# Centring in half tiles between the chain and the squares' sum, and constants sent after the fifth weight part

## What was changed

Each tile's centring is cut into two operations of 16 of the 32 channel chunks. One half stands in each step from tile 8 to tile 23, after the chain and ahead of the squares' sum; before, a whole one stood in every second step, behind the sum. SyncE sends the three constants when the fifth of the eight weight parts has landed, not the seventh, and GpSimd sends the first part of the rotary tables ahead of tile 3 of X and not behind it.

```diff
         def sync_program(e):
-            e.wait_ge(d_wk[WP - 2], 16)
+            e.wait_ge(d_wk[WP // 2], 16)
             e.dma_start(out=ident_f32[:], in_=ident[:, :]).then_inc(d_c32, 16)
             e.dma_start(out=g_kvaB[:], in_=g_kva[None, :].broadcast_to((128, KVR))).then_inc(d_c32, 16)
             e.dma_start(out=gsT[:], in_=gs[:, :]).then_inc(d_c32, 16)
...
+            tables(0)
             for it in range(NP0, TSB):
...
                 if it == NP0:
-                    tables(0)
                     e.dma_start(out=ident_bf[:], in_=ident[:, :]).then_inc(d_const, 16)
...
-            def centre(k):
+            def centre(k, part):
 
                 e.wait_ge(s_krp, k + 1)
-                e.tensor_tensor(Xv[:, k, :, :], Xv[:, k, :, :],
-                                mrB[:, k * 128:(k + 1) * 128][:, None, :].broadcast_to((128, DC, 128)),
+                c = slice(part * DC // 2, (part + 1) * DC // 2)
+                e.tensor_tensor(Xv[:, k, c, :], Xv[:, k, c, :],
+                                mrB[:, k * 128:(k + 1) * 128][:, None, :].broadcast_to((128, DC // 2, 128)),
                                 ALU.add).then_inc(v_cen, 1)
...
             for it in range(TSB):
                 chain(it)
+                if TSO <= it < 3 * TSO:
+                    centre((it - TSO) // 2, it % 2)
                 if 1 <= it < TSB - 2:
                     square_sums(it + 2)
-                if it >= TSO and it % 2 == 0 and it < 3 * TSO:
-                    centre((it - TSO) // 2)
...
-                    e.wait_ge(v_cen, TSO)
+                    e.wait_ge(v_cen, 2 * TSO)
```

## The program it belongs to

```python
xn  = layernorm(x)                              # no weight, eps 1e-5
q   = rmsnorm(xn @ w_qa, g_qa) @ w_qb           # 32 heads, 128 plain + 64 rotary
kv  = xn @ w_kva                                # 512 + 64
k, v = split(rmsnorm(kv[..., :512], g_kva) @ w_kvb)
k_rope = rope(kv[..., 512:])                    # shared by all heads
attn = softmax(concat(q, rope) @ concat(k, k_rope).T * 192**-0.5) @ v
out = x + attn @ w_o + xn @ ((U * S) @ V.T).T
```

## Where the time went without the edit

| | |
|---|---|
| time, median of 3 runs (lowest to highest) | 3359.24 us (3239.72 to 3595.66) |
| time of the profiled execution, its span | 3234.69 us, 3233.2 us |
| busy over the span: PE, ACT, DVE | 97%, 53%, 54% |
| from 0 to 80 us: PE, DVE busy; granted clock; transfers | 37.69 us, 9.19 us; 0.94; 153 GB/s |
| from 110 to 200 us: PE, DVE busy; granted clock | 89.58 us, 71.04 us; 1.00 |
| from 200 to 300 us: PE, DVE busy; granted clock | 88.05 us, 79.80 us; 0.97 |
| from 300 to 400 us: PE, DVE busy; granted clock | 96.90 us, 66.59 us; 0.98 |
| issues: X by whole tiles, X by chunks, w_kva | 1024 KB, 256 KB, 576 KB each |

### One profiled run, no edit

The page is one execution under the profiler, slowest core; times in us unless marked ns, Lnnn a source line. Parts: engine busy times, 40 slices in busy tenths (PEclk is TensorE's granted clock), DMA queues, the critical chain, the costliest instruction groups (busy, mean ns, idle before and its releaser), DMA issues.

```text
span 3233.2 us, 58881 instructions; the slowest of 8 cores (3219.7 to 3233.2 us)
## 1 busy us (share of the span) xinstructions
PE 3134.3 (97%) x20506; PEld 1530.8 (47%) x20825; DVE 1753.6 (54%) x2308; ACT 1707.4 (53%) x1988; POOL 144.9 (4%) x201
## 2 busy tenths in 40 slices
PE   4998999999999999999999999999999989999999
PEld 3776744444444444444444444444444434444444
DVE  1778611237777776766776776776777671000100
ACT  1544400057877777777777778778777770000000
POOL 2000000000000000000000000000000000000000
PEclk9999999999999999999999999999999999999999
DMA  9555654421220220230221212212202165777652
GB/s 153 93 104 95 118 80 77 67 21 16 32 24 13 32 28 13 24 35 13 24 27 21 24 19 29 24 16 32 24 13 30 30 157 111 142 141 142 146 127 59
DMA packets 166394, 191.97 MB, mean 59 GB/s; under 512 B 105568, under 2 KB 127328, under 8 KB 157408
## 3 DMA queue, kind: packets, MB, share of 16 engines
q0 software_dynamic: 133840, 130.17, 29.0%
q1 hardware_dynamic: 32272, 58.02, 6.1%
HBM read 285.29 MB, written 24.64 MB: 96 GB/s over the span
## 4 chain that ended last, share of the span: by engine, by line
PE 90%; issue 3%; DVE 3%; ACT 2%; DMA 2%; POOL 0%; DVEq 0%; SPq 0%; ACTq 0%; POOLq 0%
PE sps L925 14%; PE sps L1108 14%; PE avps L953 13%; PE fps L864 9%; PE sps L936 8%; PE fps L1029 8%; PE fps L986 7%; PE fps L998 5%; PE sps L1116 3%; PE fps L1010 3%; ACT sqx L688 2%; DMA w_kva_bf<-w_kva 1%; DVE X L486 1%; PE sps L796 1%; PE sps L795 1%
## 5 line engine op out<-in xcount | busy, mean ns | idle before, releaser
L779 ACT ACTIVATE PT<-sps,grow 128x1024 bf16<-128x1024 f32 x1024 | 1097.2, 1110 | 445.2 <-PE sps L936 314.4
L554 DVE TENSOR_TENSOR acc<-acc,PT 128x1024 f32<-128x1024 f32 x896 | 1096.8, 1224 | 433.1 <-ACT PT L779 410.5
L953 PE MATMUL avps<-PT,V1h 128*128 128x512 bf16 x1859 | 565.7, 379 | 11.8 <-ACT PT L779 0.3
L925 PE MATMUL sps<-qnopeT,knopeT 128*128 128x512 bf16 x2046 | 543.8, 378 | 12.5 <-ACT PT L779 11.6
L1029 PEld LDWEIGHTS fps<-wkvb,k_cnT 128*128 128x128 bf16 x4096 | 250.4, 98 | 164.0 <-issue 105.2
L925 PEld LDWEIGHTS sps<-qnopeT,knopeT 128*128 128x128 bf16 x2048 | 186.3, 97 | 284.1 <-issue 99.7
L658 DVE TENSOR_TENSOR stage<-sps,xres 128x512 f32<-128x512 f32 x64 | 44.2, 691 | 498.3 <-PE sps L1116 274.2
L1029 PE MATMUL fps<-wkvb,k_cnT 128*128 128x128 bf16 x4096 | 313.0, 220 | 0.1
L936 PE MATMUL sps<-qropeM,ropeP 64*128 64x512 bf16 x2048 | 310.1, 381 | 0.2 <-DMA qropeM<-qrot 0.2
L864 PE MATMUL fps<-X,wcol 128*128 128x512 bf16 x1280 | 280.5, 379 | 0.6
L986 PE MATMUL fps<-k_cnT,wkvb 128*128 128x512 bf16 x992 | 258.7, 380 | 3.4 <-issue 2.4
(11 more groups left out here) (150 smaller groups left out, 2758.8 us busy)
## 6 DMA issues: line engine op xcount, KB each, us to landing
X<-xb POOLq DMA_DIRECT2D x29, 1024.0 KB, 9.1
wo<-w_o POOLq DMA_DIRECT2D x7, 4096.0 KB, 31.1
wcol<-wcols POOLq DMA_DIRECT2D x20, 1024.0 KB, 8.9
xres<-x SPq DMA_DIRECT2D x64, 256.0 KB, 3.7
out<-stage SPq DMA_DIRECT2D x64, 256.0 KB, 2.6
wqn<-w_qb POOLq DMA_DIRECT2D x32, 384.0 KB, 8.8
wkvb<-w_kvb POOLq DMA_DIRECT2D x32, 256.0 KB, 7.2
qropeM<-qrot SPq DMA_DIRECT2D x64, 128.0 KB, 2.3
```

Source lines behind the costliest of these rows:

```text
L554: e.tensor_tensor(a[:], a[:], PT[g % 4][:], ALU.add).then_inc(v_add, 1)
L779: e.activation(PT[g % 4][:], s_ps[g % 2][:], AF.Exp, scale=SCALE, bias=grow[:, h % 2:h % 2 + 1]).then_inc(s_exp, 1)
L925: e.matmul(s_ps[gg % 2][:, v * 512:v * 512 + 512], knopeT[h % 2][:, k:k + 128], qnopeT[h % 2][:, q], start=True, stop=False)
L953: i = e.matmul(av_ps[qc][:], V1h[h % 2][:, k:k + 128], PT[g % 4][:, u * 512:u * 512 + 512], start=(p == 0 and u == 0), stop=(p == 15 and u ...
```

## Expected

The prediction took TensorE, nearly always busy, to bound the first stage, with later stages full and passing gains on. Gains of 11, 13 and 3 us sum to 27: 3234.7 - 27 is 3208 us, range 3195 to 3234.

## On the chip

Faster: a run takes 1.1% less time than it did.

The changed kernel takes 3202.01 us as a median (lowest 3201.27); the kernel before, timed beside it, 3232.70 us at its lowest. The ratio is 0.9894, with a 95% interval of 0.9865 to 0.9922: about 1.1% faster, 34 us.

A forecast was written before the change was run, and what follows sets the result against it.

The forecast's parts named there:

- the two places: First stage, TensorE's two gaps: 14.5 us before tile 3, waiting for the first `u`, and seven `k_cnT` waits totalling 15.4 us.
- the sum's three terms: First-stage gains of 11 us before tile 3, 13 us from `k_cnT` waits and 3 us from clock, together 27 us.
- the start: TensorE's gap before tile 3: constants sent earlier let the first chain begin near 66 us, winning 11 of 14.5 us.
- the centring: First-stage `k_cnT` waits: halves put where squares are still being made give VectorE steps of about 9.8 us, winning 13 of 15.4 us.
- the clock: First stage, TensorE: a clock that falls less after gaps gives a few us, counted as 3 us.
- The feared other side: If halves cost 4.4 us each like a whole, VectorE has 35 us more over 16 tiles; kernel ends near 3259 us.

## Looking back

### Why the forecast was right in kind and too small

The forecast was a gain of 27 us in the first stage, counted from the profiled execution's 3234.7 us: 3208 us, range 3195 to 3234. Measured were 3202 us and a gain of 34. The direction, the two places and the range held. The step that failed is the sizing of the sum's three terms: the start was put at 11 us and gave 13.4, the centring at 13 and gave 15.4, and the clock, for which no working was given, at 3 and gave about 5.6. That makes 34.4 us in place of 27.

**The main cause.** Two gaps of TensorE in the first stage closed, and the later stages, already full, passed the gain on. Timed alone, the centring's halves ahead of the squares' sum took the kernel from 3232.92 to 3212.47 us (lowest runs), and the new start, earlier constants and tables, to 3219.81; both together took it to 3201.27, nearly the sum of the two. TensorE's end of tile 5 came 13.6 us earlier (100.4 for 114.0 us), and the second stage 35.15 us earlier, so 21.5 us came in the tiles between.

**The centring: forecast 13 us, measured 15.4 us of waits removed, and clock besides.** That VectorE falls behind was right: its step was 10.97 us in the mean, the forecast's 11. The new step was right too, though made up otherwise. The forecast took 9.8 us, with 1.2 us of waiting filled, less the tables' two diagonals, some 0.4 us: 9.4. Measured were 9.31 us in most steps and a mean of 9.40: in the centring steps the wait was 1.6 us, the chain is shorter there, and all of the wait goes. TensorE takes 9.35 us for a tile. What was mis-sized is the remainder: the forecast kept 2.4 us of waits for the keys and gave no working for them, and none is left. A small lag costs nothing. Before, VectorE's lag behind TensorE grew from 2.9 us at tile 8 to 12.0 at tile 13, where its waits begin; in the changed kernel it stays at 0.7 to 1.5. Even 9.8 us a step would have added only 16 x 0.45, or 7 us, to it (an estimate from these numbers).

The order carries this, not the evenness. With the new start and whole centrings behind the sum the kernel took 3219.81 us at the lowest. Halves behind the sum left the step at 11.0 us and TensorE 17.7 us of waits for the keys (3220.57 us, one run); whole centrings ahead of the sum brought the step to 10.1 us and the time to 3206.82; halves ahead of it make 9.4 us and 3202.01. The reason is ScalarE's order: it makes the next squares only after the second square root of the same chain, 3.7 us of work that ends some 1.6 us after VectorE has finished the chain. Work put ahead of the sum fills that wait; behind the sum it adds to it. A half of 2.28 us fills it in every step, a whole of 4.42 us fills it in every second one.

**The start: forecast 11 us, measured 13.4.** The forecast let the first chain begin near 66 us, 12 us earlier, and kept 3.5 of the 14.5 us for tile 3 of X, queued behind the weights. The chain began at 62.24 us, 15.6 us earlier: the constants had landed by about 54, and it then waited only for TensorE's sums of the weights' columns. On the slowest cores the waits for `u` and for the squares' sum near tile 3 fell from 14.5 and 1.1 us to none and 2.2. X was less of a brake than the 3.5 us kept for it: the slowest core of the changed kernel doesn't wait for it, the seven others 0.6 to 2.3 us. That the constants did most of it and not the tables is shown by putting the tables back alone: 3203.63 us, with 1.4 us of waiting for them.

**The clock: forecast 3 us, about 5.6 by an estimate from the measured clock.** It is reckoned as the missing share of the granted clock times the stretch: before, 80 to 110 us at 0.92, 200 to 300 at 0.97 and 300 to 400 at 0.98, or 2.4 + 3.0 + 2.0 us; after, only 66 to 110 us at 0.96, 1.8 us. Half of full speed, 1.2 GHz, shows right behind the long gap: from 80 to 85 us, just after 14.5 us without a matmul, the granted clock was 0.53 in the mean. This was the term that was off by the largest share. 13.4 + 15.4 + 5.6 is 34.4 us, beside 35.15 us by which the second stage starts earlier.

**The feared other side** was that a half costs as much as a whole. It took 2.284 us, a whole one 4.415: the cut costs 0.15 us a tile. The Trainium skill's page "VectorE: DVE Perf Modes", in its section on the TRN2 errata, gives (N + 151) / 0.96 ns for an fp32 addition of two tensors of N elements a partition; taken over as an estimate to this addition of an fp32 operand to bf16, which the page doesn't name there, it makes 2.291 and 4.424 us. This case's trace agrees within 0.3%.

**Why early constants could matter at all.** Before, on the slowest core, the 10 KB of `gsT` took 21.8 us from issue to landing, from 55.89 us on, while GpSimd's queue held the transfers at 100% busy; sent near 42 us, into the same full queues, they took 11.1 us on that core and 9.2 to 11.7 on all eight. The Trainium skill's page "DMA: Bandwidth & Descriptors", section "Queues, rings and completion order", says that each DMA engine takes its queues in turn, packet by packet; the traces agree in that the small transfer was neither quick nor left to the end, but they don't show the turns themselves.

### What to carry to other kernels

When an in-order engine waits a little in every step for another engine's product, put independent work right ahead of the operation that waits, in pieces about as long as the wait or somewhat longer, so that every step has one; the same work behind that operation gained nothing here, however evenly it was cut. Compare the step's length with the bound engine's pace, and multiply the difference by the number of steps: as long as that stays within the lag at which the bound engine begins to wait (9 to 12 us here), no wait is left. And count a closed gap of the matmul engine together with the low clock behind it, here about 5.6 us beside 28.8 us of waits.

### What the runs showed of the hardware that was not expected

- Gaps of about equal total cost more clock here where single ones were longer. With the halves behind the sum, core 5 waited ten times for up to 2.0 us, 14.7 in all, and each of the seven stretches of 10 us from 230 to 300 us has a granted clock of 1.00 (300 to 330 us has 0.94). Before, with seven gaps of up to 3.1 us, 15.4 in all, 250 to 260 and 320 to 330 us were at 0.83 and 200 to 230 at 0.94. Not each long gap cost clock: 290 to 300 us, with 3.0 us without a matmul, shows 1.00.
- Constants sent in the middle of a full stream land at very different times by core. Before, they landed 11.9 to 21.8 us after their issue, the wait for the first `u` was 4.1 us on one core and 14.5 us on another, and the cores' spans lay 13.5 us apart (3219.7 to 3233.2); in the changed kernel, where no core's first chain waits for them any more, they lie 3.0 us apart (3195.6 to 3198.6).
